# Layer 3's key and value products from fp32 to three f16 products, with new stage orders and banks

## The chip, the cores and the metric

The kernel runs on all 8 cores of one Trainium2 chip. Each core takes 4 of the 32 sequences, and no core needs another's data. The metric is the device time of the slowest core in microseconds: the median of several executions. A profiled execution also leaves a trace of every core; unless said otherwise, rows are from the slowest one, core 7.

## The reference

Four layers run one after another on `x` (32 sequences, 64 tokens, width 256) with a context `ctx` (64 tokens, width 128) that all of them attend to. Layer 0 is a gated memory attention, layer 1 a self-attention, a cross-attention and a gated feed-forward layer with two sets of weights chosen by token, and layers 2 and 3 are cross-attentions with a feed-forward layer:

```python
def layer_2_or_3(x, media, media_mask, ...):
    qn = layernorm(x, ln_q_g, ln_q_b)
    q = qn @ Wq * scale
    k, v = jnp.split(media @ Wkv, 2, axis=-1)     # 128 -> 2 x 1024
    q, k, v = split_heads(q), split_heads(k), split_heads(v)   # 16 heads of 64
    sim = jnp.where(mask, einsum('bhid,bhjd->bhij', q, k), neg_inf)
    out = merge(einsum('bhij,bhjd->bhid', softmax(sim), v))
    x = x + jnp.tanh(attn_gate) * (out @ Wo)
    h = gelu(layernorm(x, ln_ff_g, ln_ff_b) @ W1) @ W2
    return x + jnp.tanh(ff_gate) * h
```

The keys and values of layer 3 depend on the context and on layer 3's weights alone, so they can be computed at any time once both are on the chip.

## The kernel before, in words

Each core holds its 4 sequences as two tiles of 128 rows (two sequences each), called g = 0 and g = 1. The work is cut into some hundred stages, small functions such as `m_k(n, g, c)`: layer n, tile g, half c of the 16 heads. The five engines each have one queue, and the order of the stages in each queue is written out by hand as a list of calls at the end of the engine's block. `BANK_USES` (line 114) says which use comes when in each of the eight PSUM banks; `fill` makes TensorE wait until a bank's earlier uses are read, `full` makes a reader wait for the product.

How a large fp32 product is made: `w_high(n, i)` on ScalarE (line 1081) or VectorE (line 1447) copies a chunk of 512 fp32 columns of weights to f16, and `w_low(n, i)` on GpSimd (line 1669) subtracts that from the fp32 chunk and keeps the difference as f16. The parts are written over the two chunks ahead of the one that is read, so chunk i also waits for the subtraction of chunk i - 2. `mm3` (line 608) then makes three f16 products where there was one in fp32:

```python
return mm(out_ap, [t for (ah, al), (bh, bl) in terms for t in ((ah, bl), (ah, bh), (al, bh))], start, stop)
```

All the large products of layers 1 to 3 go this way, except the keys and values, `m_k` and `m_v` (lines 638 and 646), which are fp32 products of the loaded weights and the context `cT`: four matmuls of 128 columns for a half of a tile's keys, one of 512 columns for a half of its values. ScalarE evicts them (`m_k`, line 1044; `m_v`, line 1052) into `km` and `vm`. Layer 3's are placed among layer 2's stages on TensorE.

SyncE issues the DMAs. Layer 3's key weights go over layer 2's once layer 2's keys are made, its value weights into the place of layer 0's (`w0`), and its other weights in four parts into `wA`, each part once a stage of layer 1 no longer needs what lies there (the first after both tiles' `dense` products). The change leaves SyncE's queue as it is.

A softmax over heads is done in two ways (`exps`, line 966; `normalise`, line 1371): the first half of the heads by one ScalarE exponential of 512 columns, the other by eight exponentials of 64 columns that sum as they go. VectorE takes the maximum, the reciprocal of the sum and the multiplication. GpSimd's spreads (`l1_spread`, `l1_cspread`, line 1665) lay layer 1's keys out by head, and its `l1_rsqrt` and `m_rsqrt` end the norms. Between the second norm of layer 1's first half and the gate and up products `l1_gu` (line 612), tile 0's rows are scaled on ScalarE, transposed on TensorE and evicted by `l1_x3T` on ScalarE (line 931), then on VectorE (line 1410).

## Time and profile before

| what | value |
|---|---|
| median of 3 runs | 183.7 us (183.14 to 183.79) |
| the profiled execution | 183.09 us |
| its span (first to last instruction, slowest core) | 181.2 us |
| spans of the eight cores | 178.7 to 181.2 us |
| TensorE busy | 159.1 us, 88% |
| VectorE, ScalarE, GpSimd busy | 119.4, 120.2, 83.4 us |
| chain that ended last | TensorE 66%, VectorE 11%, ScalarE 10%, issue 6% |

In the rows below `L386` is the line of the helper `mm` that records nearly every matmul, so a group is known by its bank, operands and shape: buffer numbers are left out, and `bank_A` stands for two banks. An fp32 matmul leaves two records, so "x8" is four fp32 matmuls. The number in brackets behind a row is the idle time of the engine before it, with what ended it. In the chain of waits each row is a piece of the time from start to end, with the engine that the time is laid to.

### The profile page before, as it was taken

The numbers are of one execution on the slowest core, as the hardware profiler recorded it, in microseconds if no ns is written. First come the engines' busy times: TensorE is split into PE (matmuls) and PEld (weight loads), VectorE is DVE, ScalarE is ACT, GpSimd is POOL, SyncE is SP. The second block draws the span as 40 slices with busy tenths as digits, with TensorE's granted clock in tenths as the row PEclk, the third lists the DMA queues.
The fourth block names the chain that finished last, engine by engine and source line by source line (L and its number), as shares of the span: only waits on it lengthen the run. The fifth ranks groups of instructions, "written<-read, shape, count | busy, mean of one in ns | idle before, by whom it ended". The sixth has DMA issues, their size and how long they took to land.

```text
span 181.2 us, 4571 instructions; the slowest of 8 cores (178.7 to 181.2 us)
## 1 busy us (share of the span) xinstructions
PE 159.1 (88%) x1770; PEld 126.5 (70%) x1770; DVE 119.4 (66%) x265; ACT 120.2 (66%) x359; POOL 83.4 (46%) x83
## 2 busy tenths in 40 slices
PE   0999979999759855988999999999999998989793
PEld 0767966755426423976696789879888886868793
DVE  0072389998977535949869687856577596667641
ACT  2233786697768968857832299999678758863440
POOL 8920278517662887566992328705603302012100
PEclk9999999999996995799999999999999999999999
DMA  5999999999730350000028500000000000000001
GB/s 99 251 290 302 352 334 325 331 338 329 260 109 0 119 233 0 5 0 0 4 86 274 224 4 0 4 2 4 0 4 0 4 0 0 4 4 0 4 0 58
DMA packets 4408, 19.73 MB, mean 109 GB/s; under 512 B 610, under 2 KB 1956, under 8 KB 2852
## 3 DMA queue, kind: packets, MB, share of 16 engines
q1 hardware_dynamic: 4388, 19.46, 33.1%
q8 instruction: 14, 0.23, 0.5%
q14 instruction: 6, 0.05, 0.1%
HBM read 19.19 MB, written 0.26 MB: 107 GB/s over the span
## 4 chain that ended last, share of the span: by engine, by line
PE 66%; DVE 11%; ACT 10%; issue 6%; POOL 3%; DMA 2%; POOLq 0%; SPq 0%; ACTq 0%; DVEq 0%
PE bank_A L386 14%; PE bank_B L386 14%; PE bank_D L386 13%; PE bank_C L386 12%; ACT e L973 6%; DVE e L1381 2%; DMA w<-in_w_mem 2%; POOL wA L1672 2%; PE bank_A L680 2%; DVE wA L1449 1%; PE bank_B L680 1%; PE bank_C L680 1%; DVE mx L1364 1%; DVE y L1334 1%; PE bank_D L523 1%
## 5 line engine op out<-in xcount | busy, mean ns | idle before, releaser
L1672 POOL TENSOR_TENSOR wA<-wA 128x512 f16<-128x512 f32 x33 | 40.2, 1227 | 23.8 <-ACT wA L887 17.4
L1672 POOL TENSOR_TENSOR wB<-wB 128x512 f16<-128x512 f32 x16 | 18.9, 1188 | 18.2 <-ACT wB L887 18.2
L1638 POOL TENSOR_TENSOR stats<-stats,neghalf 128x1 f32<-128x1 f32 x16 | 9.3, 578 | 26.8 <-DVE stats L1254 22.7
L1381 DVE TENSOR_TENSOR e<-e,mx 128x512 f32<-128x512 f32 x16 | 14.4, 903 | 0.6
L1449 DVE CAST wA<-wA 128x512 f16<-128x512 f32 x17 | 10.5, 637 | 3.9 <-POOL wA L1672 3.7
L887 ACT ACTIVATE wA<-wA 128x512 f16<-128x512 f32 x16 | 10.0, 632 | 1.9 <-DMA wA<-in_w 1.6
L887 ACT ACTIVATE wB<-wB 128x512 f16<-128x512 f32 x16 | 9.8, 631 | 0.2
L386 PEld LDWEIGHTS bank_B<-k,wA 128*128 128x128 f16 x84 | 6.5, 118 | 3.3 <-issue 3.3
L386 PE MATMUL bank_C<-wA,at 128*128 128x256 f16 x72 | 8.5, 272 | 0.2 <-DVE at L1492 0.2
L386 PE MATMUL bank_B<-k,wA 128*128 128x128 f16 x84 | 6.8, 257 | 1.9 <-DVE k L1414 1.9
L1498 DVE TENSOR_TENSOR at<-e,at 128x512 f16<-128x512 f32 x8 | 5.5, 690 | 4.2 <-ACT at L1079 4.2
L386 PEld LDWEIGHTS bank_C<-wA,at 128*128 128x128 f16 x72 | 6.8, 98 | 1.3 <-issue 0.6
L1453 DVE TENSOR_SCALAR pT<-x,stats 128x256 f32<-128x256 f32 x8 | 4.1, 515 | 5.4 <-POOL stats L1638 5.4
L978 ACT ACTIVATE e<-e 128x512 f32<-128x512 f32 x8 | 5.1, 639 | 3.5 <-DVE e L1368 3.5
L1379 DVE RECIPROCAL mx<-mx 128x8 f32<-128x8 f32 x16 | 3.2, 202 | 6.2 <-ACT e L973 6.0
L973 ACT ACTIVATE e<-bank_A,mx 128x64 f32<-128x64 f32 x24 | 7.1, 326 | 0.1
L887 ACT ACTIVATE k<-bank_A 128x512 f32<-128x512 f32 (+1 forms) x5 | 2.9, 571 | 6.5 <-PE bank_A L386 6.5
L973 ACT ACTIVATE e<-bank_B,mx 128x64 f32<-128x64 f32 x24 | 7.1, 333 | 0.0
L386 PE MATMUL bank_A<-wA,y 128*128 128x256 f32 x24 | 5.9, 389 | 1.1 <-DVE y L1334 1.1
L386 PE MATMUL bank_A<-cT,w 128*128 128x128 f32 x8 | 2.3, 438 | 5.0 <-DMA w<-in_w_mem 5.0
L1305 DVE TENSOR_REDUCE mx<-bank_C 128x1 f32<-128x128 f32 x2 | 0.6, 292 | 8.9 <-PE bank_C L386 8.8
L887 ACT ACTIVATE vm<-bank_C 64x256 f32<-64x256 f32 x16 | 6.1, 378 | 0.2
(324 smaller groups left out, 473.0 us busy)
## 6 DMA issues: line engine op xcount, KB each, us to landing
wB<-in_w SPq DMA_DIRECT2D x5, 1024.0 KB, 31.5
wA<-in_w SPq DMA_DIRECT2D x4, 1024.0 KB, 12.1
wA<-in_w SPq DMA_DIRECT2D x2, 1536.0 KB, 11.3
wA<-in_w SPq DMA_DIRECT2D x1, 1792.0 KB, 27.6
wA<-in_w SPq DMA_DIRECT2D x2, 512.0 KB, 9.9
wA<-in_w SPq DMA_DIRECT2D x1, 768.0 KB, 21.5
w<-in_w_gate SPq DMA_DIRECT2D x1, 512.0 KB, 5.7
wB<-in_w SPq DMA_DIRECT2D x1, 512.0 KB, 4.0
```

The source lines that it names most:

```text
L386: last = nc.tensor.matmul(out_ap, lhsT, rhs, start=start and i == 0, stop=stop and i == len(terms) - 1)
L680: last = nc.tensor.matmul(ps[of_sequence(b), j * P:(j + 1) * P], Q[g][:, r, of_sequence(b)], KM[g][:, r, b].rearrange("p a s -> p (a s)"), ...
L887: return nc.scalar.activation(dst, src, ACT.Copy, scale=scale)
L973: last = nc.scalar.activation(e[c][g][:, own], ps[:, own], ACT.Exp, bias=mx[c][g][:, 0, h:h + 1], accum_out=mx[c][g][:, 1, h:h + 1])
L978: nc.scalar.activation(e[c][g][:], e[c][g][:], ACT.Exp).then_inc(a[g]["exp"], 1)
L1379: nc.vector.reciprocal(mx[c][g][:, 0, :], mx[c][g][:, 1, :]).then_inc(a[g]["rinv"], 1)
L1381: nc.vector.tensor_tensor(heads(e[c][g][:]), heads(e[c][g][:]), mx[c][g][:, 0, :].unsqueeze(2).broadcast_to([P, NH // NC, S]), ALU.mult).t ...
L1449: nc.vector.tensor_copy(split_parts(n, i)[0], loaded_chunk(n, i)).then_inc(s_high[n], 1)
L1453: nc.vector.tensor_scalar(xn[g], x[g], stats[g][:, 6:7], stats[g][:, 9:10], ALU.subtract, ALU.mult).then_inc(sM[g]["xn"], 1)
L1498: nc.vector.tensor_tensor(lo, e[c][g][:], hi, ALU.subtract).then_inc(sM[g]["h"], 1)
L1638: nc.gpsimd.tensor_tensor(stats[g][:, 9:10], stats[g][:, col:col + 1], neghalf[:], ALU.pow).then_inc(sems["r"], 1)
L1672: nc.gpsimd.tensor_tensor(lo, loaded_chunk(n, i), hi, ALU.subtract).then_inc(s_split[n], 1)
```

## The change

The two weight matrices of layer 3's keys and values and the context get a high and a low f16 part, like the other weights. `high_3` on ScalarE and `low_3` on GpSimd make them: one copy and one subtraction for the context (256 columns), two of each for the keys' weights and for the values' (512 columns each). The parts go into a new tile `c16`, a new tile `k3_high` for the first half of the keys' high part, and otherwise over the fp32 weights or free columns of `w0`. Layer 3's `m_k` and `m_v` then use `mm3`.

```diff
-        WV = {2: wB[:, WM_V:WM_Q], 3: w0[:, 0:INNER]}
+        WV = {2: wB[:, WM_V:WM_Q], 3: w0[:, CHUNK // 2:CHUNK // 2 + INNER]}
+
+        k3_high = sb("k3_high", [P, CHUNK // 2])
+        c16 = sb("c16", [P, 2, NT * P], F16)
...
+        def parts_3(which, c):
+
+            if which == "c":
+                return c16[:, 0], c16[:, 1]
+            at = c * CHUNK
+            low = loaded_3(which, c)[:, 0:CHUNK // 2].bitcast(F16)
+            if which == "k":
+                high = k3_high[:] if c == 0 else WK[3][:, at - CHUNK // 2:at]
+            else:
+                high = w0[:, at:at + CHUNK // 2]
+            return high.bitcast(F16), low
+
+        def high_wait_3(eng, which, c):
+
+            eng.wait_ge(s_load["cT"] if which == "c" else s_w3[which], 16)
+            if c:
+                eng.wait_ge(s_split[which], c)
...
             def m_k(n, g, c):
                 ps, done = fill(pe, f"k{c}.{n}", g)
-                pe.wait_ge(s_w2[0] if n == 2 else s_w3["k"], 16)
+                if n == 2:
+                    pe.wait_ge(s_w2[0], 16)
+                else:
+                    pe.wait_ge(s_split["c"], 1)
+                    pe.wait_ge(s_split["k"], c + 1)
                 for i in range(4):
                     f = (4 * c + i) * P
-                    last = mm(ps[:, i * P:(i + 1) * P], [(WK[n][:, f:f + P], cT[g])])
+                    if n == 2:
+                        last = mm(ps[:, i * P:(i + 1) * P], [(WK[n][:, f:f + P], cT[g])])
+                    else:
+                        last = mm3(ps[:, i * P:(i + 1) * P], [([w[:, i * P:(i + 1) * P] for w in parts_3("k", c)], context_parts(g))])
...
             def m_v(n, g, c):
                 ps, done = fill(pe, f"v{c}.{n}", g)
-                pe.wait_ge(s_w2[0] if n == 2 else s_w3["v"], 16)
-                mm(ps[:], [(cT[g], WV[n][:, c * 512:(c + 1) * 512])]).then_inc(done, 1)
+                if n == 2:
+                    pe.wait_ge(s_w2[0], 16)
+                    mm(ps[:], [(cT[g], WV[n][:, c * 512:(c + 1) * 512])]).then_inc(done, 1)
+                else:
+                    pe.wait_ge(s_split["c"], 1)
+                    pe.wait_ge(s_split["v"], c + 1)
+                    mm3(ps[:], [(context_parts(g), parts_3("v", c))]).then_inc(done, 1)
...
+            def high_3(which, c):
+                high_wait_3(act, which, c)
+                copy(parts_3(which, c)[0], loaded_3(which, c)).then_inc(s_high[which], 1)
...
+            def low_3(which, c):
+                hi, lo = parts_3(which, c)
+                pool.wait_ge(s_high[which], c + 1)
+                nc.gpsimd.tensor_tensor(lo, loaded_3(which, c), hi, ALU.subtract).then_inc(s_split[which], 1)
```

All bank uses are dealt out anew, and the lists of stages of the four engines are written in another order. Two calls show the kind, the spread of tile 1's cross keys and the first query chunk of layer 3:

```diff
             l1_spread(1)
             w_low(1, 4)
+            l1_cspread(1)
+            l1_rsqrt(0, 1)
             w_low(1, 5)
-            l1_rsqrt(0, 1)
             w_low(1, 6)
             w_low(1, 7)
             w_low(1, 8)
-            l1_cspread(1)
             w_low(1, 9)
...
             l1_cq(1)
+            l1_x3T(0)
+            w_high(2, 2)
+            w_high(2, 3)
             w_high(3, 0)
-            l1_x3T(0)
-            w_high(3, 1)
```

Three places of the queues follow, each as it was and as it is. First GpSimd in layer 1's self-attention (`k1_1<-kT_1` and `k1_1<-kcT_1` are tile 1's spreads of its own and of its cross keys, `wA` and `wB` are subtractions for layers 1 and 2, `stats` the norms). Before:

```order
L332 TENSOR_TENSOR k1_1<-kT_1,cst 128x512
L1672 TENSOR_TENSOR wA<-wA 128x512 x2
L1638 TENSOR_TENSOR stats_0<-stats_0,neghalf 128x1
L1672 TENSOR_TENSOR wA<-wA 128x512 x3
L332 TENSOR_TENSOR k1_1<-kcT_1,cst 128x1024
L1672 TENSOR_TENSOR wA<-wA 128x512
L1672 TENSOR_TENSOR wB<-wB 128x512
L1672 TENSOR_TENSOR wA<-wA 128x512
L1638 TENSOR_TENSOR stats_1<-stats_1,neghalf 128x1
L1672 TENSOR_TENSOR wB<-wB 128x512
L1638 TENSOR_TENSOR stats_0<-stats_0,neghalf 128x1
L1672 TENSOR_TENSOR wA<-wA 128x512 x2
```

and now:

```order
L356 TENSOR_TENSOR k1_1<-kT_1,cst 128x512
L1720 TENSOR_TENSOR wA<-wA 128x512
L356 TENSOR_TENSOR k1_1<-kcT_1,cst 128x1024
L1686 TENSOR_TENSOR stats_0<-stats_0,neghalf 128x1
L1720 TENSOR_TENSOR wA<-wA 128x512 x5
L1720 TENSOR_TENSOR wB<-wB 128x512
L1725 TENSOR_TENSOR c16<-cT,c16 128x256
L1720 TENSOR_TENSOR wB<-wB 128x512
L1720 TENSOR_TENSOR wA<-wA 128x512
L1686 TENSOR_TENSOR stats_1<-stats_1,neghalf 128x1
L1725 TENSOR_TENSOR w0<-w0 128x512
L1686 TENSOR_TENSOR stats_0<-stats_0,neghalf 128x1
```

The spread of the cross keys stood behind two subtractions, a norm and three more subtractions, and now stands behind one subtraction; the subtractions for the context (`c16`) and the first value chunk (`w0`) are new.

Second ScalarE on the way to layer 1's gate and up (`k1_0<-bank,par` is `l1_x3T(0)`, `y_1<-bank,par` tile 1's transposed rows for its cross-attention, `pT0_0<-x,r_of_0` the scaled rows of tile 0, `wA` here layer 3's first query chunks). Before:

```order
L887 ACTIVATE wB<-wB 128x512
L922 ACTIVATE pT0_1<-x,stats_1 128x256
L904 ACTIVATE pT0_0,stats_0<-x 128x257
L887 ACTIVATE wB<-wB 128x512
L940 ACTIVATE y_1<-bank_A1,par 128x128 x2
L926 ACTIVATE r_of_0<-shares,stats_0 128x2
L929 ACTIVATE pT0_0<-x,r_of_0 128x256 x2
L887 ACTIVATE y_1<-bank_A0 128x128
L887 ACTIVATE wA<-wA 128x512
L934 ACTIVATE k1_0<-bank_D1,par 128x2x128 x2
```

and now:

```order
L926 ACTIVATE w0<-w0 128x512
L961 ACTIVATE pT0_1<-x,stats_1 128x256
L943 ACTIVATE pT0_0,stats_0<-x 128x257
L939 ACTIVATE gates<-par 128x4
L979 ACTIVATE y_1<-bank_B1,par 128x128 x2
L965 ACTIVATE r_of_0<-shares,stats_0 128x2
L968 ACTIVATE pT0_0<-x,r_of_0 128x256 x2
L926 ACTIVATE k3_high<-wB 128x512
L926 ACTIVATE y_1<-bank_D1 128x128
L973 ACTIVATE k1_0<-bank_B0,par 128x2x128 x2
L926 ACTIVATE wB<-wB 128x512 x2
L926 ACTIVATE wA<-wA 128x512
```

The copies of layer 2's and 3's chunks went behind `l1_x3T(0)`; a copy of the first value chunk (`w0`) and of the first key chunk (`k3_high`) and the gates' tanh stand ahead of it.

Third ScalarE between layer 2's query evictions (`k1_0<-bank` without `par` are tile 0's two halves, `k1_1<-bank` tile 1's; `km_0` a key eviction; `e` an exponential). Before:

```order
L887 ACTIVATE k1_0<-bank_B1 128x512
L887 ACTIVATE wB<-wB 128x512
L887 ACTIVATE k1_0<-bank_C1 128x512
L978 ACTIVATE e0_0<-e0_0 128x512
L887 ACTIVATE km_0<-bank_A1 64x8x64 x2
L887 ACTIVATE wA<-wA 128x512
L900 ACTIVATE gates<-par 128x4
L887 ACTIVATE wB<-wB 128x512
L973 ACTIVATE e1_0,mx1_0<-bank_A0,mx1_0 128x64 x8
L887 ACTIVATE k1_1<-bank_A1 128x512
```

and now:

```order
L926 ACTIVATE k1_0<-bank_C1 128x512
L926 ACTIVATE w0<-w0 128x512
L926 ACTIVATE wB<-wB 128x512
L926 ACTIVATE km_0<-bank_A0 64x8x64 x2
L926 ACTIVATE wB<-wB 128x512 x2
L926 ACTIVATE k1_0<-bank_D0 128x512
L926 ACTIVATE wA<-wA 128x512
L926 ACTIVATE km_0<-bank_C0 64x8x64 x2
L1017 ACTIVATE e0_0<-e0_0 128x512
L926 ACTIVATE wB<-wB 128x512 x2
L1012 ACTIVATE e1_0,mx1_0<-bank_C1,mx1_0 128x64 x8
L926 ACTIVATE k1_1<-bank_B0 128x512
```

Between the first two query evictions there was one copy; now there are four and a key eviction in two halves, which stood ahead of layer 1's gate and up.

## Rows read from the trace of the kernel before

**Rows 1.** Page, part 1: busy time, share of the span and instructions of TensorE.

```profile
PE 159.1 (88%) x1770; PEld 126.5 (70%) x1770; DVE 119.4 (66%) x265; ACT 120.2 (66%) x359; POOL 83.4 (46%) x83
```

**Rows 2.** Windows: stretch, length; PE, PEld, DVE, ACT, POOL busy (count); PEclk, DMA share, GB/s.

```profile
60.00:70.00 10.00, 6.83 (x56) 3.60 (x54) 3.33 (x7) 7.80 (x22) 9.37 (x10) 0.74 0.45 160
66.00:67.00 1.00, 1.00 (x6) 0.81 (x5) 1.00 (x1) 0.52 (x2) 1.00 (x2) 0.50 0.06 12
100.00:110.00 10.00, 9.93 (x129) 8.19 (x126) 7.10 (x16) 6.95 (x26) 4.02 (x4) 1.00 0.24 98
110.00:120.00 10.00, 10.00 (x152) 8.98 (x150) 7.40 (x12) 9.63 (x33) 6.11 (x6) 1.00 0.01 2
140.00:150.00 10.00, 10.00 (x148) 8.62 (x145) 7.40 (x18) 6.92 (x18) 1.71 (x2) 1.00 0.01 2
```

**Rows 3.** Cores: span and mean granted TensorE clock.

```profile
core 6: 178.7 us, clock 0.990
core 7: 181.2 us, clock 0.971
```

**Rows 4.** Timeline of TensorE, before gate and up: start, us, instruction, idle before.

```profile
65.27 1.19 PE L386 MATMUL bank_A<-y,wA 128*128 128x128 f32 x4 [1.53 <-ACT y L940]
66.39 1.09 PE L471 MATMUL bank_D<-cst,pT 128*128 128x128 f32 x4
```

**Rows 5.** Chain of waits, layer 1's gate and up: start us, us, what.

```profile
70.35 5.08 PE bank_B L386 x48
75.43 2.68 PE bank_D L386 x48
```

**Rows 6.** Chain of waits, layer 3's products among layer 2's and similar f16 groups.

```profile
96.30 2.59 PE bank_D L386 x12
...
104.04 0.95 PE bank_A L386 x8
...
120.02 0.86 PE bank_B L386 x2
...
122.49 1.09 PE bank_D L386 x8
...
126.30 1.34 PE bank_B L386 x24
...
137.62 0.91 PE bank_D L386 x2
```

**Rows 7.** Page, part 5: subtractions on GpSimd, copies on ScalarE (busy us, mean ns).

```profile
L1672 POOL TENSOR_TENSOR wB<-wB 128x512 f16<-128x512 f32 x16 | 18.9, 1188 | 18.2 <-ACT wB L887 18.2
...
L887 ACT ACTIVATE wB<-wB 128x512 f16<-128x512 f32 x16 | 9.8, 631 | 0.2
```

**Rows 8.** Timeline of GpSimd: the spread of tile 1's cross keys, one subtraction.

```profile
51.23 1.91 POOL L332 TENSOR_TENSOR k<-kcT,cst 128x1024 f32<-128x1024 f32 x1
...
76.44 1.16 POOL L1672 TENSOR_TENSOR wB<-wB 128x512 f16<-128x512 f32 x1 [2.62 <-ACT wB L887]
```

**Rows 9.** Timeline of ScalarE: evictions and copies with the idle time before them.

```profile
54.50 0.60 ACT L887 ACTIVATE pT<-bank_D 128x512 f32<-128x512 f32 x1 [1.41 <-PE bank_D L523]
...
67.87 0.63 ACT L887 ACTIVATE wA<-wA 128x512 f16<-128x512 f32 x1 [1.09 <-DMA wA<-in_w]
68.41 0.82 ACT L934 ACTIVATE k<-bank_D,par 128x256 f16<-128x256 f32 x2
...
104.08 0.60 ACT L887 ACTIVATE k<-bank_C 128x512 f32<-128x512 f32 x1 [2.70 <-PE bank_C L386]
```

**Rows 10.** Timeline of VectorE: casts and softmax multiplications.

```profile
27.40 0.76 DVE L1449 CAST wA<-wA 128x512 f16<-128x512 f32 x2
...
32.45 1.28 DVE L1449 CAST wA<-wA 128x512 f16<-128x512 f32 x1 [0.23 <-issue]
...
49.01 0.69 DVE L1381 TENSOR_TENSOR e<-e,mx 128x512 f32<-128x512 f32 x1
...
51.31 2.37 DVE L1381 TENSOR_TENSOR e<-e,mx 128x512 f32<-128x512 f32 x1
```

More of the change, by code:

```diff
@@ L267, in build_program @@
         s_out = sem("stored")
-        s_high, s_split = ({n: sem(f"weights_{what}_{n}") for n in split_of} for what in ("high", "split"))
+        s_high, s_split = ({n: sem(f"weights_{what}_{n}") for n in (*split_of, "c", "k", "v")} for what in ("high", "split"))
         def split_parts(n, i):
@@ L297, in high_wait, with loaded_3 @@
                     eng.wait_ge(filled[use], v)
+        def loaded_3(which, c):
+            return {"c": cT_all[:], "k": WK[3][:, c * CHUNK:(c + 1) * CHUNK], "v": WV[3][:, c * CHUNK:(c + 1) * CHUNK]}[which]
+        def parts_3(which, c):
[12 more added lines that the diff above has]
+                eng.wait_ge(s_split[which], c)
         def split_weight(n, at, size):
@@ L1154, in _ @@
             l1_tanh(0, 0)
-            w_high(2, 5)
+            w_high(2, 4)
+            w_high(3, 1)
             l1_cpT(1, 0)
             l1_cpT(1, 1)
+            l1_cpv(1, 0)
             l1_tanh(0, 1)
-            l1_cpv(1, 0)
+            high_3("k", 1)
+            w_high(3, 2)
             l1_cpv(1, 1)
+            w_high(2, 5)
+            l1_tanh(0, 2)
+            l1_squares(1, 2)
+            l1_rows(1, 2)
             w_high(2, 6)
+            l1_x3T(1)
+            w_high(3, 3)
@@ L1178, in _ @@
             m_q(2, 0, 0)
+            high_3("v", 1)
+            w_high(2, 9)
+            m_k(2, 0, 1)
+            w_high(2, 10)
             w_high(2, 11)
             m_q(2, 0, 1)
+            w_high(3, 6)
+            m_k(3, 0, 0)
             m_s(2, 0, 0)
-            m_k(3, 0, 0)
-            w_high(3, 6)
-            setup_gates()
             w_high(2, 12)
+            w_high(2, 13)
             m_s(2, 0, 1)
             m_q(2, 1, 0)
+            w_high(3, 7)
             m_pT(2, 0, 0)
-            w_high(3, 7)
@@ L1705, in _ @@
             w_low(1, 12)
+            w_low(1, 13)
             w_low(2, 2)
-            w_low(1, 13)
+            low_3("k", 0)
+            w_low(3, 0)
             w_low(2, 3)
@@ L1710, in _ @@
             w_low(1, 14)
+            w_low(1, 15)
             w_low(2, 5)
-            w_low(1, 15)
+            l1_rsqrt(1, 2)
             w_low(1, 16)
             w_low(2, 6)
-            l1_rsqrt(1, 2)
+            low_3("k", 1)
+            w_low(3, 1)
+            m_rsqrt(2, 0, 0)
+            w_low(3, 2)
+            w_low(3, 3)
+            w_low(3, 4)
             w_low(2, 7)
@@ L1731, in _ @@
             w_low(3, 7)
+            w_low(2, 13)
             w_low(3, 8)
-            w_low(2, 13)
             w_low(3, 9)
+            low_3("v", 1)
+            w_low(3, 10)
             m_rsqrt(2, 0, 1)
-            w_low(3, 10)
             w_low(3, 11)
+            w_low(3, 12)
             w_low(2, 14)
```

182 lines of the change are left out of this document (85 added, 97 removed), and 46 rows, old and new, of the table BANK_USES.

## The prediction

> **What bounds the kernel now.** I read four views, in this order: the windows of ten microseconds, the cores with their clock, the chain of waits, and the timeline of single engines where the chain leaves TensorE. The profiled execution took 183.09 us, its span 181.2 us; 1.9 us lie around the span. It stands 0.6 us under the median of the runs shown (183.7; 183.14 to 183.79).
>
> TensorE is busy for 88% of the span [rows 1], but not evenly. From 100 to 150 us the windows show it full, 9.93 to 10.00 us of every 10 [rows 2], and the chain there is one matmul group after another. From 60 to 70 us it is 68% busy [rows 2]: in layer 1's two attentions and on the way to that layer's gate and up products it waits for VectorE and ScalarE. So a product that gets cheaper after 100 us pays at once if its operands and evictions keep up; before 70 us only a shorter chain over VectorE, ScalarE and GpSimd pays.
>
> Two facts of the machine matter beside that. The cores end between 178.7 and 181.2 us, and the longer one has the lower clock [rows 3]. On core 7 the granted clock is 0.50 (the 1.2 GHz level) at 66 us [rows 2], after TensorE had stood still for 1.53 us [rows 4], and the first 48 matmuls of gate and up take 5.08 us where the next 48 take 2.68 [rows 5]. That is a lottery of 2.4 us.
>
> **The products (removed and added).** Layer 3 has four key groups of four fp32 matmuls, 128 columns each, and four value groups of one fp32 matmul of 512 columns. A key group costs 0.95 to 1.09 us and a value group 0.86 to 0.91 us (first and last of four each) [rows 6]: 4 x 1.05 + 4 x 0.88 = 7.7 us. The new key group is twelve f16 matmuls of 128x128; 24 of that form take 1.34 us, so 0.67. The new value group is three f16 matmuls of 512 columns; twelve take 2.59 us, so 0.65 [rows 6]. That is 5.3 us. TensorE saves 2.4 us, 1.5 with the keys and 0.9 with the values, all in the full stretch.
>
> By these rows a key group is 1.6 times and a value group 1.35 times its new form. The Trainium skill ("FP8 and Floating Point Precision", TensorE Precision Notes) counts four passes for a true fp32 product, against three f16 products here, so 4 to 3 for both; the value rows agree and the key rows are dearer. By the rule the keys would save 4 x 0.22 = 0.9 us, and the sum below would be 0.6 us smaller.
>
> **The splits (added).** One f16 copy of the context (256 columns) and four of 128x512 go to ScalarE, and as many subtractions to GpSimd. A 128x512 copy takes 631 ns, a subtraction 1188 ns [rows 7]: ScalarE gains 4 x 0.63 + 0.4 = 2.9 us of work, GpSimd 4 x 1.19 + 0.6 = 5.4 us (0.4 and 0.6 for the context are estimates, a little over half of a full chunk). Three of the five lie ahead of gate and up, where both engines have gaps; GpSimd's longest there is 2.62 us [rows 8]. I cost these at nothing. If that cover were gone, each costs its 1.19 us.
>
> The late ones are not free. Between the evictions of layer 2's first query half and of its second, ScalarE now has four copies (one the second value chunk, three of layer 2) and a key eviction in two halves that stood ahead of layer 1's gate and up; before it had one copy. In the trace ScalarE waited 2.70 us there [rows 9]. The added work is 3 x 0.63 + 1.2 (the key eviction, as two halves of a 128x512 copy each) = 3.1 us, so the second eviction comes some 0.4 us late. Behind it stand layer 3's first key eviction, an exponential and three copies (two before), then the eight exponentials by head, and only then the queries of the second tile, for whose scores TensorE waits. The low part of the attention output, on VectorE, waits for ScalarE in the same way. I take 1.0 us given back; the bounds are nothing (the gaps hide it) and the whole 2.4 us. **Net -1.4 us, between -2.4 and 0.**
>
> **Layer 1's softmax (moved).** GpSimd's spread of tile 1's cross keys moves from behind nine subtractions to behind the fifth. In the trace it runs from 51.23 us for 1.91 us [rows 8], and a VectorE multiplication that takes 0.69 us elsewhere takes 2.37 us beside it, on the chain [rows 10]. At its new place VectorE mostly reads banks. So 1.7 us can go. What is late next: ScalarE's eviction of the transposed probabilities, which waited 1.41 us for TensorE [rows 9], behind a value eviction that stays; and one cast more stands ahead of VectorE's next maximum (two took 0.76 us [rows 10]). I take **-1.2 us**. Bounds: -1.7, and 0, if a subtraction takes the spread's place beside the multiplication. Tile 0's spread moves too, to where VectorE has a cast ahead of its first maximum; there stood two casts, the second of 1.28 us [rows 10], now one. One cast goes, one spread comes: nothing.
>
> This slowing follows the rule of the Trainium skill that speaks against the change ("SBUF — State Buffer", SBUF: two separate sides): a VectorE instruction with two SBUF inputs, or in a two-port mode, and GpSimd's hold one pair of ports in turn, for a whole instruction. The trace agrees, 2.37 us against 0.69. Each added subtraction is one more such holder, which is rival (d).
>
> **The way to gate and up (moved).** ScalarE's first eviction of the transposed rows stood behind a copy of layer 3's first query chunk, which waited 1.09 us for its DMA; it began at 68.41 us [rows 9], though the transposes ended at 67.48 (66.39 + 1.09) [rows 4]. That copy and another one, which stood ahead of the second tile's cross-attention rows, are now behind it. In front come the gates' tanh (an estimate of 0.2 us) and the first key chunk's copy (0.63 us), whose DMA waits only for layer 2's keys and layer 0's gate. 0.93 + 0.63 - 0.83 = **-0.7 us**; bounds -1.5 and 0. The query chunks' DMA is still issued after the dense products; nobody on the chain waits for it now.
>
> The other moves in layer 2 put layer 3's products between the same neighbours or near them; beyond the wait above I cost them at nothing, under the cover of a full TensorE. Layer 3's own stages keep TensorE's order.
>
> **Sum.** -1.4 - 1.2 - 0.7 = -3.3 us: 179.8 us for the profiled execution, and in medians 183.7 - 3.3 = **180.4 us**.
>
> **The rivals.** (a) Only the products pay: another GpSimd instruction stands beside the multiplication, and the way to gate and up stays as long. For it: GpSimd is 94% busy from 60 to 70 us [rows 2]. 183.7 - 1.4 = 182.3. (b) Everything is taken in: -2.4 - 1.7 - 1.5 = -5.6 us, 178.1 in medians, 177.5 from the profiled time. For it: ScalarE's gaps; against it: it is 96% busy from 110 to 120 us [rows 2]. A shorter slow-clock stretch on all cores ends here too. (c) Nothing remains: ScalarE's lateness takes the 2.4 us and layer 1 keeps its waits: 183.7. (d) Slower: the added subtractions each meet a VectorE instruction on the chain, in the softmaxes of layer 1 and layer 2. Price 1.19 us each; the third eats the forecast (3.6 us), from the fourth on it is slower by more than can be called equal if one displaced subtraction joins them, 5 x 1.19 = 5.95: 183.7 - 3.3 + 5.95 = 186.4. For it: such meetings stand twice on the chain of before [rows 10]. Against it: many VectorE instructions there read banks, or have slack. That the change does not do what it says is excluded by the diff: each of layer 3's key and value products goes through `mm3`.
>
> **Chances.** Forecast (179.0 to 181.8) 0.50, (a) 0.18, (b) 0.14, (c) 0.08, (d) 0.10. A measurement of this kernel can tell about 0.5%, 0.9 us, from no change: forecast, (a) and (b) are faster, 0.82; 0.02 of (a) go to no change, as it lies near the bound. Faster 0.80, same 0.10, slower 0.10. The range leaves out (d) and the edge of (b): 177.4 to 183.8.
>
> **What would show it.** Right: layer 3's key groups at 0.67 us and value groups at 0.65 in the chain; the multiplication after tile 1's exponentials by head near 0.7 us; the first gate and up matmul 1.9 us earlier than 70.35 us [rows 5]; no wait for a DMA on ScalarE before it; from there to layer 3's first queries 1.4 us less at the same clock. Wrong: that last stretch as long as before, with TensorE waiting for ScalarE's query evictions; VectorE instructions of 0.7 us stretched to 2 us at new places; or a slow clock that covers the second 48 matmuls too (2.4 us more).

## The result, and the profile after

The changed kernel takes 182.24 us (median of 8 runs) against 183.9 for the kernel before (8 runs on the same chip): a ratio of 0.9877, with an interval of 0.9831 to 0.9924, or 2.3 us less. The forecast was 180.4 us and 3.3 us less. The measurement is shorter than before, as forecast, lies inside the range, and is 1.8 us above the forecast's number. On another chip the same kernel took 180.28 us, a ratio of 0.9817 (0.9779 to 0.9854; e5 below). Ratios here leave out executions in which one die took clearly longer at a lower granted clock; medians do not.

The profiled execution took 180.94 us (before: 183.09), its span 179.2 us on core 7 (core 1: 175.2). TensorE's busy time:

```profile
PE 160.4 (90%) x1790; PEld 126.3 (71%) x1790; DVE 116.6 (65%) x265; ACT 122.4 (68%) x364; POOL 89.4 (50%) x88
```

TensorE is busy for 1.3 us longer than before [rows 1], although its products got cheaper. Either some of its work ran at a lower clock, or a busy TensorE is partly a waiting one. The windows show the first. They are of core 7 (columns as in rows 2), the first three as in rows 2 and the last two new:

```profile
60.00:70.00 10.00, 6.78 (x59) 3.65 (x60) 5.26 (x11) 8.09 (x23) 9.21 (x9) 0.84 0.47 160
100.00:110.00 10.00, 10.00 (x135) 8.42 (x131) 8.18 (x17) 9.25 (x30) 7.53 (x8) 0.86 0.03 12
110.00:120.00 10.00, 9.94 (x153) 8.26 (x153) 6.88 (x15) 9.68 (x32) 7.83 (x7) 1.00 0.01 2
...
24.00:31.00 7.00, 7.00 (x31) 5.30 (x30) 4.34 (x13) 6.07 (x18) 3.70 (x5) 0.82 1.04 329
98.00:106.00 8.00, 8.00 (x91) 6.04 (x90) 5.35 (x13) 7.41 (x14) 4.21 (x5) 0.82 0.27 84
```

and the last one on core 0:

```profile
98.00:106.00 8.00, 8.00 (x104) 6.00 (x103) 6.00 (x15) 7.74 (x15) 4.50 (x5) 1.00 0.26 110
```

Cores 4 to 7 ran these two stretches at a granted clock of 0.81 or 0.82, cores 0 to 3 at 1.00. On the chip of e5 every core had 1.00 there, and so had every core of the kernel before in its profiled execution. It hides part of the gain in this run, as core 7 is the last to end.

So the stretches have to be compared over all cores. The table gives the medians over the eight cores of the time between the starts of stages on TensorE, read from the timelines: layer 1's first queries (first tile, first half), the scores of tile 0, the scores of tile 1, tile 0's cross dense product, gate and up, layer 2's first queries, layer 3's first queries, the end of TensorE's last product.

| kernel | start to queries | to scores 0 | to scores 1 | to cross dense | to gate and up | to queries of 2 | to queries of 3 | to the end |
|---|---|---|---|---|---|---|---|---|
| before | 23.4 | 7.57 | 13.03 | 17.73 | 7.64 | 27.54 | 42.68 | 37.34 |
| changed | 25.4 | 8.28 | 12.15 | 16.18 | 6.80 | 27.05 | 42.12 | 37.25 |
| changed, other chip (e5) | 25.0 | 7.55 | 12.15 | 16.20 | 6.35 | 27.31 | 41.75 | 37.25 |

From the scores of tile 0 to layer 2's first queries the change takes out more than was forecast; from there to layer 3's first queries less (0.93 us in e5, with the granted clock at 1.00); and the opening, which the prediction did not mention, loses 2 us. The opening on core 7, in TensorE's timeline:

```profile
4.67 1.06 PE L410 MATMUL bank_A<-w,cT 128*128 128x256 f32 x2
6.42 1.22 PE L410 MATMUL bank_A<-cT,w 128*128 128x128 f32 x4 [0.69 <-ACT k L926]
...
11.70 2.08 PE L410 MATMUL bank_B<-w,xT 128*128 128x256 f32 x4
```

The second row is the second tile's memory product of layer 0. It waits 0.69 us for ScalarE to read the first tile's out of the same bank. The last row is the first gate product of layer 0; on five of the eight cores it takes 2.08 us, on the other three 1.13, as on all eight cores of the kernel before.

VectorE on core 7 behind tile 1's exponentials by head:

```profile
53.10 0.20 DVE L1427 RECIPROCAL mx<-mx 128x8 f32<-128x8 f32 x1 [1.03 <-ACT e L1012]
53.34 0.69 DVE L1429 TENSOR_TENSOR e<-e,mx 128x512 f32<-128x512 f32 x1
```

The multiplication that took 2.37 us [rows 10] takes 0.69, on all eight cores. ScalarE on the way to gate and up:

```profile
64.60 0.19 ACT L939 ACTIVATE gates<-par 128x4 f32<-128x4 f32 x1
64.82 0.63 ACT L979 ACTIVATE y<-bank_B,par 128x128 f32<-128x128 f32 x2
65.36 0.30 ACT L965 ACTIVATE r_of<-shares,stats 128x2 f32<-128x2 f32 x1
...
67.82 0.84 ACT L973 ACTIVATE k<-bank_B,par 128x256 f16<-128x256 f32 x2 [0.54 <-PE bank_B L495]
```

The last row is the eviction of tile 0's transposed rows; it now waits for TensorE alone and no longer stands behind a DMA [rows 9]. And the chain in layer 2, where the new products stand (start, length, what):

```profile
117.96 0.65 PE bank_C L410 x3
118.61 0.67 PE bank_A L410 x12
...
131.00 0.74 DVE y L1506 x2
131.74 0.02 issue
131.76 0.30 DVE y L1512
132.07 0.02 issue
132.09 0.44 DVE y L1514
132.53 0.14 issue
132.66 1.50 PE bank_D L410 x24
```

A value group takes 0.65 us and a key group 0.67, as forecast. But the chain leaves TensorE for 1.66 us of VectorE, ahead of tile 1's first feed-forward product: in the kernel before a value product of layer 3 stood in that place. TensorE itself works through most of it and stands still for 0.39 us.

### The profile page after: what moved, and what is told of

It is laid out like the page before. It is cut to its first block, busy times and chain, and to the rows that moved or that the text cites. A ratio compares the mean times of both kernels' runs of the same rounds, so it can differ in the third digit from the quotient of the medians.

```text
span 179.2 us, 4622 instructions; the slowest of 8 cores (175.2 to 179.2 us)
## 1 busy us (share of the span) xinstructions
PE 160.4 (90%) x1790; PEld 126.3 (71%) x1790; DVE 116.6 (65%) x265; ACT 122.4 (68%) x364; POOL 89.4 (50%) x88
## 4 chain that ended last, share of the span: by engine, by line
PE 70%; ACT 13%; DVE 7%; issue 6%; DMA 1%; POOL 1%; POOLq 0%; SPq 0%; ACTq 0%; DVEq 0%
PE bank_B L410 14%; PE bank_C L410 14%; PE bank_D L410 14%; PE bank_A L410 13%; ACT e L1012 5%; PE bank_C L719 2%; DMA w<-in_w_mem 1%; ACT pT L926 1%; PE bank_B L719 1%; PE bank_B L537 1%; PE bank_C L600 1%; PE bank_B L495 1%; PE bank_A L547 1%; DVE k L356 1%; PE bank_B L547 1%
## 5 line engine op out<-in xcount | busy, mean ns | idle before, releaser
L1429 DVE TENSOR_TENSOR e<-e,mx 128x512 f32<-128x512 f32 x16 | 12.9, 807 | 0.6
L1497 DVE CAST wA<-wA 128x512 f16<-128x512 f32 x17 | 8.7, 535 | 3.5 <-POOL wA L1720 3.5
L926 ACT ACTIVATE wB<-wB 128x512 f16<-128x512 f32 x17 | 10.4, 628 | 0.0
L410 PE MATMUL bank_B<-wA,at 128*128 128x256 f16 (+1 forms) x74 | 9.0, 276 | 0.2 <-DVE at L1540 0.2
L410 PEld LDWEIGHTS bank_B<-k,wA 128*128 128x128 f16 x132 | 7.7, 99 | 1.7 <-issue 1.7
L410 PEld LDWEIGHTS bank_B<-wA,at 128*128 128x128 f16 (+1 forms) x74 | 7.2, 100 | 1.4 <-issue 0.6
L410 PE MATMUL bank_B<-k,wA 128*128 128x128 f16 x132 | 8.1, 222 | 0.1
L1012 ACT ACTIVATE e<-bank_C,mx 128x64 f32<-128x64 f32 x24 | 7.2, 332 | 0.2 <-DVE mx L1412 0.2
L410 PE MATMUL bank_D<-wA,at 128*128 128x256 f16 (+2 forms) x30 | 5.6, 327 | 1.1 <-ACT at L926 1.1
L410 PE MATMUL bank_A<-y,wA 128*128 128x128 f16 x96 | 6.0, 219 | 0.0
```

The costliest lines, as they stand in the source:

```text
L410: last = nc.tensor.matmul(out_ap, lhsT, rhs, start=start and i == 0, stop=stop and i == len(terms) - 1)
L926: return nc.scalar.activation(dst, src, ACT.Copy, scale=scale)
L1012: last = nc.scalar.activation(e[c][g][:, own], ps[:, own], ACT.Exp, bias=mx[c][g][:, 0, h:h + 1], accum_out=mx[c][g][:, 1, h:h + 1])
L1429: nc.vector.tensor_tensor(heads(e[c][g][:]), heads(e[c][g][:]), mx[c][g][:, 0, :].unsqueeze(2).broadcast_to([P, NH // NC, S]), ALU.mult).t ...
L1497: nc.vector.tensor_copy(split_parts(n, i)[0], loaded_chunk(n, i)).then_inc(s_high[n], 1)
```

## The experiments

Twelve kernels, on three chips (e1 to e4, e5 to e8, e9 to e12), each timed against the kernel before on the same chip. The ratio is to that kernel.

**e1: the bank of the second memory product.**

```diff
-    "A0": [("ckv", 0, 1), ...
-    "A1": [("mem", 0, 1), ("mem", 1, 1), ("mc", 1, 2), ...
+    "A0": [("mem", 1, 1), ("ckv", 0, 1), ...
+    "A1": [("mem", 0, 1), ("mc", 1, 2), ...
```

> The changed kernel with one use of a PSUM bank put back: the second tile's memory product of layer 0 goes to A0 again instead of A1, where the first tile's lies. In the changed kernel TensorE waits 0.69 us for ScalarE's eviction before that product, five of the eight cores then run the first gate product of layer 0 in 2.08 us instead of 1.13, and layer 1's first queries start at 25.4 us (median of the cores; 23.5 to 26.6) against 23.4 before the change. Theory (the wait keeps TensorE's clock low for longer): no wait before the product, 1.13 us on all eight cores, first queries at 23.0 to 24.2 us, and the whole 1.5 to 2.5 us shorter than the changed kernel, some 179.5 to 180.5. Rival (the slow first products come from the other order of stages, or by chance): only the 0.69 us go, 2.08 us stays on several cores, first queries at 24.7, the whole 181.5.

Measured: 177.25 us, 0.9695 (0.9643 to 0.9748). Core 7's timeline of TensorE:

```profile
5.57 1.06 PE L410 MATMUL bank_A<-cT,w 128*128 128x128 f32 x4
...
9.54 1.13 PE L410 MATMUL bank_B<-w,xT 128*128 128x256 f32 x4
```

No wait, 1.13 us on all eight cores, first queries at 23.2 us in the median. Theory confirmed: the ratio is 1.2% below that of the changed kernel in e5, 2.2 us, and some 5.5 us are gone from the kernel before. The time itself is lower than the 179.5 to 180.5 us expected, which started from the run with the clock of 0.82.

**e2: the same slip made in the kernel before.**

```diff
-    "A0": [("mem", 1, 1), ("rope", 0, 1), ...
-    "A1": [("mem", 0, 1), ("t", 0, 1), ...
+    "A0": [("rope", 0, 1), ...
+    "A1": [("mem", 0, 1), ("mem", 1, 1), ("t", 0, 1), ...
```

> The kernel before, with the same use of a bank moved the other way: both memory products of layer 0 in A1. Theory (the wait keeps the clock low): TensorE waits 0.69 us before the second product, the first gate product takes 2.08 us on several cores, the median of the first queries moves from 23.4 to about 25, and the whole is 0.7 to 2.5 us longer than the kernel before. Rival (order or chance): the 0.69 us alone, or nothing, as later waits of the opening take it in; 1.13 us on all cores; the whole 0 to 0.7 us longer.

Measured: 186.73 us, 1.0196 (1.0129 to 1.0264), 3.6 us longer. The second memory product waits 0.69 us, the gate product is slow on four cores, and the first queries start at 26.6 us. On core 1:

```profile
6.25 1.22 PE L386 MATMUL bank_A<-cT,w 128*128 128x128 f32 x4 [0.69 <-ACT k L887]
...
11.53 2.07 PE L386 MATMUL bank_B<-w,xT 128*128 128x256 f32 x4
```

With the order of the stages left alone, the rival falls.

**e3: fp32 products in the new order.** Layer 3's keys and values are fp32 products again; the five copies and subtractions are left out.

```diff
-                        last = mm3(ps[:, i * P:(i + 1) * P], [([w[:, i * P:(i + 1) * P] for w in parts_3("k", c)], context_parts(g))])
+                    last = mm(ps[:, i * P:(i + 1) * P], [(WK[n][:, f:f + P], cT[g])])
...
-            high_3("k", 0)
...
-            low_3("k", 0)
```

> The changed kernel with layer 3's keys and values as fp32 products again and without their five copies and five subtractions; the new orders and banks stay. TensorE's time for the eight groups goes up by 2.3 us (4.17 + 3.67 against 2.90 + 2.60). Theory A (the dearer products only fill waits that the cheaper ones leave open in layer 2): from layer 2's first queries to layer 3's first queries 42.9 us on undisturbed cores, 1.2 more than the 41.7 of the changed kernel. Theory B (the new order gave the time away, the products pay in full): 44.0, 2.3 more. Theory C, the prediction's (ScalarE's late query evictions gave 1.0 us back, from the added copies and the key eviction): without the copies ScalarE is on time again and the stretch is 1.3 to 1.4 us longer, with a wait of TensorE for ScalarE in the changed kernel that goes here.

Measured: 180.56 us, 0.9865 (0.9816 to 0.9915). Between layer 2's and layer 3's first queries 42.7 us on every core, 0.9 more than the 41.75 of the changed kernel at a granted clock of 1.00 (e5): nearest to theory A, less than it said. Theory B falls. Theory C falls too, as no idle time of TensorE in that stretch is laid to ScalarE in the changed kernel, on any core, so there was none to go.

**e4: the products alone, in the old order.** To the kernel before are added the f16 products, the five copies and the five subtractions; nothing else moves. The two subtractions that matter:

```diff
             w_low(1, 14)
+            low_3("v", 0)
+            low_3("k", 0)
             w_low(2, 5)
```

> The kernel before, its orders and banks kept, with the three f16 products for layer 3's keys and values; the five copies stand in gaps of ScalarE's queue (one each behind the first exponential, two ahead of tile 1's cross-attention exponentials, two between layer 1's second feed-forward and layer 2's query evictions), the subtractions in gaps of GpSimd's. The prediction's term: 1.4 us shorter than the kernel before, of 2.4 saved on TensorE (bounds 0 and 2.4), so from layer 2's first queries to layer 3's first queries 41.1 to 41.5 us against 42.5 to 42.9. Rival (the products cover waits): 0.3 to 0.9 us shorter, with new waits of TensorE for VectorE before layer 2's feed-forward products of tile 1. Rival (splits cost): no gain, with VectorE instructions of 0.7 us stretched beside the new subtractions.

Measured: 187.13 us, 1.0216 (1.0156 to 1.0275), 1.6 to 2.8% longer. From gate and up to layer 2's first queries it takes 31.5 us (before: 27.5). On core 1, GpSimd, VectorE and TensorE:

```profile
73.41 1.16 POOL L1726 TENSOR_TENSOR w<-w 128x512 f16<-128x512 f32 x1
74.52 1.61 POOL L1726 TENSOR_TENSOR wB<-wB,k_high 128x512 f16<-128x512 f32 x1
```

```profile
73.65 1.46 DVE L1429 TENSOR_TENSOR e<-e,mx 128x512 f32<-128x512 f32 x1
75.04 2.67 DVE L1497 CAST wA<-wA 128x512 f16<-128x512 f32 x2
77.63 0.19 DVE L1427 RECIPROCAL mx<-mx 128x8 f32<-128x8 f32 x1
77.86 1.41 DVE L1429 TENSOR_TENSOR e<-e,mx 128x512 f32<-128x512 f32 x1
```

```profile
79.42 0.63 PE L547 MATMUL bank_D<-cst,e 128*128 128x128 f32 x4 [1.99 <-DVE e L1429]
```

The subtractions stand beside the softmax of tile 1's cross-attention. Two multiplications of 0.69 us take 1.46 and 1.41, two casts that take 0.75 together take 2.67, and TensorE stands still for 1.99 us. This is the mechanism of rival (d), at a place that the change mostly avoids. It is also the rule that the prediction cited from the Trainium skill ("SBUF — State Buffer", SBUF: two separate sides): VectorE's two-input and two-port instructions and GpSimd's take turns at one pair of ports. These rows agree with it.

**e10: the same with the subtractions moved to later gaps.**

```diff
-            low_3("v", 0)
-            low_3("k", 0)
             w_low(2, 5)
...
             w_low(3, 4)
+            low_3("k", 0)
             w_low(2, 11)
+            low_3("k", 1)
             m_rsqrt(2, 1, 0)
+            low_3("v", 0)
```

> The same kernel as e4_products, with four of the five subtractions, and the copies that wait for them, moved to later gaps of GpSimd's queue, away from tile 1's cross-attention softmax: those of the first chunks of keys and values to 95 and 102 us, of the second chunks behind them. Theory (e4_products lost its time because subtractions stood beside VectorE's multiplications and casts of that softmax, 1.4 to 2.7 us in place of 0.7): layer 1's feed-forward begins and ends as in the kernel before, and the whole is within 0.5 us of the kernel before, as the old order showed no gain from the products in its layer 2 stretch (42.41 against 42.46 us). Rival 1 (the products pay once the splits cost nothing): 1.0 to 1.4 us shorter. Rival 2 (the copies on ScalarE did it, not the subtractions): still 3 us or more longer than the kernel before.

Measured: 184.45 us, 1.0113 (1.0069 to 1.0157). From gate and up to layer 2's first queries 27.75 us, as before: the subtractions beside the softmax did it, not the copies. But the whole is 0.7 to 1.6% longer, which none of the three expected. Layer 2's stretch takes 43.2 us on every core (before: 42.5 to 42.9), which is some 0.5 us; the rest, about 1.5 us by the ratio, is not placed. On core 1 TensorE waits there:

```profile
102.53 0.41 PE L486 MATMUL bank_D<-cst,pT 128*128 128x128 f32 x2 [0.61 <-DVE pT L1501]
...
116.28 0.63 PE L547 MATMUL bank_D<-cst,e 128*128 128x128 f32 x4 [0.86 <-DVE e L1429]
```

TensorE reaches its next operands before VectorE has them, and the saving turns into waits. A part of the first wait is the moved subtraction: beside it the scaling of tile 1's rows (`pT`) takes 0.66 us, against 0.40 in the kernel before. In e4, without a subtraction there, the two waits are 0.35 and 0.23 us, and the stretch takes 42.45 us on every core.

**e5: the changed kernel again.** No edit.

> The changed kernel once more, on the chip of this call, as the base for the others. In the run shown one die's granted clock stood at 0.81 from 24 to 31 us and from 98 to 107 us on all its four cores, which the runs of the four experiments before this one, on another chip, did not show. If those stretches belong to the chip and not to the kernel: about 179.5 to 180.5 us here without them, so that the change is worth 3.0 to 3.5 us. If they belong to the kernel: 182, with the stretches again. In both cases the first gate product takes 2.08 us on several cores.

Measured: 180.28 us, 0.9817 (0.9779 to 0.9854), 3.4 us less than before. No stretch at a clock of 0.82; the gate product takes 2.08 us on four cores. So the kernel alone does not bring these stretches; what did, no run tells.

**e6: tile 1's spread back.** To e1:

```diff
             w_low(1, 4)
-            l1_cspread(1)
             l1_rsqrt(0, 1)
...
             w_low(1, 8)
+            l1_cspread(1)
```

> The kernel of e1_bank with GpSimd's spread of tile 1's cross keys back behind the subtraction of chunk 8. Theory (the spread stretches VectorE's multiplication on the chain): the multiplication takes 2.3 to 2.4 us again, tile 1's second transposition of probabilities starts 1.2 to 1.5 us later after tile 1's scores (9.0 us instead of 7.6), and the whole is 1.2 to 1.5 us longer than e1_bank: 178.5. Rival (the value evictions and GpSimd's other work hold the same place): under 0.4 us.

Measured: 178.91 us, 0.9756 (0.9723 to 0.9788), 0.6% over e1: the size is near the theory's, the place is not. The multiplication stays at 0.69 us. On core 1 the spread stands at 52.35 us and meets a cast, which takes 0.4 us elsewhere:

```profile
52.35 1.91 POOL L356 TENSOR_TENSOR k<-kcT,cst 128x1024 f32<-128x1024 f32 x1
```

```profile
50.01 0.69 DVE L1429 TENSOR_TENSOR e<-e,mx 128x512 f32<-128x512 f32 x1
...
53.22 1.33 DVE L1497 CAST wA<-wA 128x512 f16<-128x512 f32 x1
```

That cast and the subtractions behind the spread, beside which one multiplication of tile 0's cross-attention takes 1.30 us instead of 0.69, come with 0.6 us more in that cross-attention and 0.2 more on the way to gate and up.

**e9: tile 1's spread alone, in the kernel before.**

```diff
             w_low(1, 4)
+            l1_cspread(1)
             w_low(1, 5)
...
-            l1_cspread(1)
```

> The kernel before, with one line of GpSimd's queue moved: the spread of tile 1's cross keys stands behind the subtraction of chunk 4, as in the change, and nothing else is changed. In e6_spread_back the spread met a cast and not the multiplication, since the casts stand in another order there; this run asks the same of the old order. Theory (the prediction's term): the multiplication behind tile 1's exponentials by head takes 0.7 us instead of 2.37, tile 1's second transposition of probabilities starts 7.6 us after tile 1's scores instead of 9.0, and the whole is 1.2 to 1.5 us shorter than the kernel before. Rival (another GpSimd instruction takes the spread's place there, or the eviction of a value product ends last): under 0.5 us.

Measured: 185.16 us in the median, but a ratio of 0.9948 (0.9914 to 0.9981), about 0.9 us shorter. The multiplication takes 0.69 us, but tile 1's second transposition starts 8.65 us after the scores, not 7.6. On core 1, GpSimd, VectorE and TensorE:

```profile
43.20 2.08 POOL L332 TENSOR_TENSOR k<-kcT,cst 128x1024 f32<-128x1024 f32 x1
```

```profile
43.44 2.12 DVE L1449 CAST wA<-wA 128x512 f16<-128x512 f32 x1
45.49 0.47 DVE L1392 SCALAR_TENSOR_TENSOR x<-bank_D,shares,x 128x256 f32<-128x256 f32 x1
```

```profile
48.34 0.41 PE L462 MATMUL bank_A<-cst,pT 128*128 128x128 f32 x2 [1.34 <-ACT pT L922]
```

At its new place the spread meets a cast, 2.12 us instead of 0.42. Behind the cast stands the addition of tile 0's dense product to its rows (`x`), and so the norm, the scaling and the transposition of those rows come late; TensorE waits 1.34 us for them. In the changed kernel no cast is in the way of that addition, where VectorE waits 2.0 us for TensorE. By these rows the spread's move pays in full only with the casts in another order; the casts alone were not tried.

**e7: the query chunk's copy back.** To e1:

```diff
             l1_cq(1)
+            w_high(3, 0)
             l1_x3T(0)
             w_high(2, 2)
             w_high(2, 3)
-            w_high(3, 0)
```

> The kernel of e1_bank with ScalarE's copy of layer 3's first query chunk back ahead of the eviction of tile 0's transposed rows. Theory (the copy's DMA wait was on the way to gate and up): ScalarE waits about 1 us for the DMA there, gate and up begin 0.6 to 1.1 us later after the transposes, 178.0 for the whole, and more where the slow clock lasts longer. Rival (the transposes end after the DMA has landed): under 0.3 us.

Measured: 177.5 us, 0.9687 (0.9654 to 0.9721), the same as e1. On no core did the copy wait for its DMA. In the kernel before it waited on four of eight (1.09 to 2.00 us), and not at all on the others, where it also stood. On the four that waited its DMA took 8.6 to 9.1 us from issue to landing, on the four that did not 7.4 to 7.6; on the eight cores of e7 it took 6.1 to 8.0. The rival holds: in the new order the copy's place makes no difference, as the DMA has landed. Why it lands sooner there, no run shows.

**e8: fp32 products on e1.** The edit of e3, to e1.

> The kernel of e1_bank with layer 3's keys and values as fp32 products and without the five copies and subtractions, as in e3_fp32, now without the lottery of the opening. What the f16 products are worth in the new order: by e3_fp32's trace 0.9 us (42.67 against 41.75 us from layer 2's first queries to layer 3's), so 178.2; by the prediction's term 1.4, 178.7; by TensorE's own saving 2.3, 179.6; if the splits cost as much as the products save, 177.3.

Measured: 178.87 us, 0.9750 (0.9718 to 0.9782), 1.4 us longer than e7 on the same chip. Layer 2's stretch takes 42.68 us against 41.76 in e1: 0.92 us. The chain of core 2 there (start, length, what):

```profile
98.50 0.95 PE bank_C L410 x8
99.44 0.89 PE bank_B L410 x8
...
115.01 0.89 PE bank_A L410 x8
...
116.34 0.89 PE bank_B L410 x8
```

The four fp32 key groups take 0.89 to 0.95 us, where the rows of before had 0.95 to 1.09 [rows 6]. TensorE's waits in that stretch on core 2, first e1, then e8:

```profile
104.42 0.63 PE L547 MATMUL bank_A<-cst,e 128*128 128x128 f32 x4 [0.18 <-DVE e L1429]
128.03 1.50 PE L410 MATMUL bank_D<-y,wB 128*128 128x128 f16 x24 [0.39 <-DVE y L1514]
```

```profile
129.45 1.50 PE L410 MATMUL bank_D<-y,wB 128*128 128x128 f16 x24 [0.39 <-DVE y L1497]
```

The wait ahead of the feed-forward product is as long with fp32 products: the new order made it. The cheaper products opened the other one.

**e11: a filler moved.** To e1, one value product and its eviction:

```diff
             m_wo(2, 0, 1)
-            m_v(3, 1, 0)
             m_k(3, 1, 0)
...
             m_w2(2, 0, 1)
+            m_v(3, 1, 0)
             m_w1(2, 1, 0)
```

> The kernel of e1_bank with one value product of layer 3 (tile 1, first half) moved from ahead of tile 1's transposed probabilities to ahead of tile 1's first feed-forward product in layer 2, where TensorE waits 0.39 us for VectorE, and its eviction on ScalarE behind the next one. Theory (the eight products fill waits for VectorE, so a filler taken from one place opens a wait at the other): the wait at the feed-forward product goes, one of 0.4 to 0.6 us opens at the second transposition of tile 1's probabilities, and the stretch from layer 2's first to layer 3's first queries stays at 41.8 us within 0.2. Rival (the filler was not needed where it stood): 0.4 to 0.6 us shorter, 41.3.

Measured: 41.97 us for the stretch, 0.2 longer than in e1. The wait ahead of the feed-forward product is gone, and on core 1 this one opened:

```profile
115.65 0.63 PE L547 MATMUL bank_D<-cst,e 128*128 128x128 f32 x4 [0.59 <-DVE e L1429]
```

The theory holds: with the filler the wait moved, and nothing was gained. The whole took 178.52 us (0.9767), 1.3 us longer than e1 where 0.2 was expected: in the profiled execution core 7 ended 1.8 us after the next. In its opening, TensorE waited for a DMA:

```profile
8.23 0.66 PE L410 MATMUL bank_C<-k,xT 128*128 128x128 f32 x4
10.65 1.19 PE L410 MATMUL bank_B<-bias_row,ones_row 1*128 1x256 f32 x2 [1.77 <-DMA w<-in_w_gate]
11.77 2.08 PE L410 MATMUL bank_B<-w,xT 128*128 128x256 f32 x4
```

Here there was no bank to wait for. TensorE had come to speed (0.66 us for four matmuls that took 1.17 on core 0 of the changed kernel), stood still for 1.77 us, and ran the next ones at half that speed. Whether the timed runs of e11 met this more often than e1's cannot be told.

**e12: the gates' tanh.** To e1:

```diff
             l1_squares(0, 2)
-            setup_gates()
             l1_x2T(1)
...
             l1_tanh(0, 0)
+            setup_gates()
```

> The kernel of e1_bank with the gates' tanh on ScalarE moved from ahead of tile 1's transposed rows to behind the first feed-forward tanh of layer 1. What the prediction put at 0.2 us on the way to gate and up: theory, tile 0's transposes and the gate and up products 0.2 us earlier after the cross-attention's dense product, the whole 0.2 us shorter (177.1). Rival (hidden): nothing.

Measured: 177.54 us, 0.9725 (0.9697 to 0.9753); from the cross dense product to tile 0's transposes 3.72 us, as in e1. ScalarE's next step there (`r_of`) also waits for GpSimd's norm (0.55 us), which ends no earlier. Hidden: the rival holds.

## Why the prediction was right, and where it was wrong

In the ratios of runs, the way from the kernel before to the changed one has three steps. The new orders without the slip of the bank and with fp32 products (e8) give 0.9750, 4.6 us off 183.5. The products and splits give another 1.0 to 1.2 us (e8 against e1 and e7; 1.4 by the medians of e8 and e7). The shared bank takes back 1.2% (e5, 0.9817, against e1, 0.9695): 2.2 us. That they lead to e5's -3.4 us is no further evidence, as the steps are taken between these runs. The forecast had -1.4 for the products and -1.9 for the orders, and nothing for the bank. That its sum came out near is luck: the orders gave 2.7 us more than it had, and the bank took 2.2 back. Of the 4.6 us, the medians over the cores place 1.5 from tile 1's scores to the cross dense product, 0.9 between the two tiles' scores, 0.8 on the way to gate and up, 0.25 in the opening, and 0.6 behind gate and up, where the slow clock scatters (below); some 0.5 is not placed.

**The step that failed** is one that the prediction hardly took: it costed "the other moves in layer 2" at nothing, and the bank uses, all dealt out anew, have no term in its sum. The diff dealt out both memory products of layer 0 to A1, one behind the other. That opens a wait of 0.69 us, as e1 and e2 show, in the first microseconds of TensorE's work. What it costs is more than the wait, because on many cores the matmuls behind it run at half speed for longer. The prediction had named the slow clock ahead of gate and up as a lottery of 2.4 us, but looked for it only where the rows of before showed it, and not for a new stillness elsewhere. In the profiled executions, 18 of the 32 cores with the shared bank (the changed kernel, e2, e3, e5) ran the first gate product in 2.07 or 2.08 us. Of the 80 without it, one did (e11's core 7, after its DMA wait of 1.77 us), and one took 1.76 us (e8's core 7, after one of 0.73 us). Why the other 14 of the 32, with the same wait, came to speed in time, no run shows.

**The products.** TensorE's saving was put at 2.4 us. The new groups are as forecast, 0.67 and 0.65 us. The old ones were mis-sized: a key group was taken at 1.05 us from rows of before, and in the new order three of the four fp32 groups take 0.89 (e8). By the starts of groups, fp32 costs 7.2 us there and f16 5.5: 1.7 us saved. By their starts, the key groups of before take 1.00 us, the first of them 1.18: beside the product they hold another 0.1 us or more, perhaps waits too short to be listed, and a row of the chain was read as the price of a product. The rule cited from the Trainium skill ("FP8 and Floating Point Precision", TensorE Precision Notes), four passes against three, gives 0.67 x 4/3 = 0.89. The measurement agrees with the rule, and the net that the prediction worked out by it (0.6 us less than its own 1.4) was nearer to the 0.92 measured.

**The give-back.** Its mechanism was wrong. ScalarE's later query evictions cost TensorE nothing between layer 2's and layer 3's first queries. By the starts of groups, 0.34 of the 0.8 us that do not come through goes at one place, the transposition of tile 0's probabilities in layer 2 (on core 2, 1.68 us behind the query product ahead of it in e1, 1.34 in e8): it waits for VectorE's multiplication, with 0.18 us of that listed as idle. The rest goes in pieces of 0.13 us and less, and what takes them is not shown. So layer 3's products fill waits for VectorE there, and a cheaper filler fills less. e11 moves such a filler, and its wait goes from one place to another without a gain. In the old order little comes through: 42.45 us on every core in e4, where the kernel before has some 42.5 on four cores and 42.9 on four, and 43.2 in e10, with subtractions in the stretch. In the new order it is 0.9 of the 1.7 us.

**Layer 1's softmax.** The multiplication fell to 0.69 us as forecast, and from tile 1's scores to the cross dense product 1.5 us went (17.73 to 16.20) where 1.2 was put: right, a little small. e9 shows that the spread's move alone gives less in the old order, as it meets a cast there, and e6 that in the new order a spread at its old place meets another. Tile 0's spread and the cast in front of the first maximum were put at nothing. From tile 0's scores to tile 1's, 0.88 us went (13.03 to 12.15, on every core). One cast of 0.72 us (core 0) stands there now, where there stood two, the second of 1.28 us [rows 10]. The spread that came in its place stands there beside the maximum, which reads a bank and takes 0.69 us as elsewhere; on cores 4 to 7 of that run, with the lower clock ahead of it, the spread meets the cast, which takes 1.34 us. By the start of that maximum 0.7 of the 0.88 us lie here. No run isolated this.

**The way to gate and up.** -0.7 was put, -0.84 measured (7.64 to 6.80), and the named cause is a part of it. The DMA wait of before hit four cores only, whose way took 8.07 to 8.60 us; on the other four it took 7.20. In the five kernels with the old order (before, e2, e4, e9, e10) 21 of 40 cores have that wait, up to 2.00 us, and every way longer than 7.21 us is theirs. It is gone in the changed kernel, but not because the copy moved behind: e7 puts the copy back and nothing is lost. On the four cores without the wait 0.4 us went. A copy of layer 2's weights had stood ahead of tile 1's rows on ScalarE; now r_of starts with the norm's end. That is read from the timelines and was not tried alone. The tanh and the key copy that came in front were put at 0.83 us and cost nothing that shows; for the tanh e12 tried it, and e8 leaves the key copy out with a way of 6.80 us, as e7 has with it.

**The splits** at nothing: where the change places them, no cost shows in the time, but rival (d)'s meeting is there. The first multiplication of tile 1's cross-attention takes 1.48 to 1.59 us on seven cores of the changed kernel; without the splits (e8) it takes 0.69 on all eight. On core 0, where a subtraction of GpSimd starts at 68.52 us in e1 (first the row of e1, then of e8):

```profile
68.61 1.62 DVE L1429 TENSOR_TENSOR e<-e,mx 128x512 f32<-128x512 f32 x1
```

```profile
70.10 0.20 DVE L1410 RECIPROCAL mx<-mx 128x8 f32<-128x8 f32 x1 [0.80 <-ACT e L1000]
```

Without the subtractions VectorE waits 0.80 us there for ScalarE's exponentials, and the stretched multiplication only fills that wait. From gate and up to layer 2's first queries the medians are 26.65 us in e1 and 27.35 in e7, both with the splits, and 26.94 in e8 without: the slow clock in gate and up scatters by more (its first 48 matmuls take 2.94 us on core 7 of e1, 3.75 on core 7 of e8), so a cost of a few tenths would not show. Placed beside this softmax so that two casts and the second multiplication are met too, they cost 4 us (e4). Rival (d) is real, and what decides it is the place of the subtractions, not their number.

**What the prediction said would show it.** Key and value groups, multiplication and the missing DMA wait came as written. The first gate and up matmul came 0.6 us earlier on core 7 (69.78 us), not 1.9, as the opening had lost what was won there. From gate and up to layer 3's first queries it said 1.4 us less; in medians it is 1.2 on e5's chip.

The version that beats both kernels is e1: 177.25 us, and e7, which differs from it by one copy's place, 177.5.

## What to carry to other kernels

Go through a new allocation of banks use by use, above all in the opening: two products that follow each other in one bank are a wait, and on TensorE a wait before it had come up to speed cost three times its length here. Price an operation by its shortest rows, and ask what the longer ones hold beside it. Before a product is made cheaper, look at what stands behind it: if that waits for another engine, the product was a filler, and a part of its saving turns into waiting: here 0.8 of 1.7 us did not come through even in the new order.

## What the runs showed of the hardware

A stillness of 0.69 us near the beginning made the first gate product take 2.08 us instead of 1.13 on about half of the cores (18 of 32), though the windows of core 7 give the granted clock there as 1.00: in the opening it shows in the durations only. In the shown run one die was granted 0.81 to 0.82 on average, between the two levels (0.50 and 1.00), in two stretches of 7 and 8 us, with TensorE no fuller in the second than on the other die (8.00 of 8.00 us on cores 0 and 7); two other chips, with e1, e3, e5 and e8, gave 1.00 there, and so did the profiled execution of the kernel before.
